# Attention started after the first head quad, with the other projections and the second half interleaved between its matmuls

### Which function is being tuned?

```python
# per core: x [2048, 1024] f32, 16 heads of 64
xn = layernorm(x) * gamma
q, k, v = xn @ Wq, *split(xn @ Wkv)          # [16, 2048, 64] each
q = rotary(q) * 64 ** -0.5
k = rotary(k)
kt = einsum('hnd,hde->hne', k, W_bilinear)
attn = softmax(q @ kt.T)                      # [16, 2048, 2048]
y = layernorm(x + (attn @ v) @ Wo)
y_prev = y shifted down by one token
xr = mu_r * y + (1 - mu_r) * y_prev
xk = mu_k * y + (1 - mu_k) * y_prev
r = sigmoid(xr @ W_r.T)
out = layernorm(y + r * (square(relu(xk @ W_k.T)) @ W_v.T))
```

### What does the change do?

A plan, made when the program is built, lists all work outside attention as jobs in three lists. START runs alone: layernorm and transposes, V for the first eight heads (and part of the rest), and the five items of the first quad (k for all tokens, q for the first 512). DURING runs between attention's matmuls: the other key items and first query items, the rest of V, the query items of the other tokens, and then the second half of each finished group of 512 tokens, for three groups. AFTER is the last group's second half. TensorE's generator `during()` yields after every matmul or pair, and a job advances a plan clock counted in units, by 1/5 of a unit for a matmul of a projection and by 1/2.9 for one of the second half; the other engines take each job on behind the pair of units in which the plan has it end.

Attention's results and sums now have one bank each, and the jobs of DURING the last two banks. The sums are formed by four matmuls of 256 columns on 32 partitions each, in place of two of 512 columns on 64. At a block's end VectorE copies results and sums out, takes the reciprocal of 256 columns in place of 512 and spreads it with eight copies, and GpSimd multiplies. The norms are squared by VectorE, no longer by ScalarE, and the constants are formed for each quad and once for the query items of the other tokens. Layernorm's scaling in the third stage and the mixing products are VectorE's too. Weights of the second half no longer stay in SBUF: they go through four half-matrix buffers and are read anew for each group of tokens. The first stage has 16 buffers for x in place of eight. The diff, cut to its core:

```diff
+ITEMS = []
+for _qd in range(NQD):
+    ITEMS += [("k", _qd, nt) for nt in range(NNT)] + [("q", _qd, 0)]
+for _qd in reversed(range(NQD)):
+    ITEMS += [("q", _qd, nt) for nt in range(1, NNT)]
+NI = len(ITEMS)
...
+def _make_plan():
+    start, first, rest = [], [], []
+    start += [("ln1", 0)] + [("x", 0, ch) for ch in range(NCH)]
+    for nt in range(NNT):
+        if nt + 1 < NNT:
+            start.append(("ln1", nt + 1))
+        start += [("v", tt, 0) for tt in range(4 * nt, 4 * nt + 4)]
+        if nt + 1 < NNT:
+            start += [("x", nt + 1, ch) for ch in range(NCH)]
+    def quad(g):
+        jobs = []
+        for i in range(5):
+            it = 5 * g + i
+            jobs += [("e", it), ("o", it)]
+            if i > 0:
+                jobs.append(("b", it - 1))
+        return jobs
+    def guard(g):
+        return {1: [("sq", "k", 2 * g)],
+                2: [("n", "k", 2 * g), ("sq", "k", 2 * g + 1)],
+                3: [("n", "k", 2 * g + 1), ("sq", "q0", g)],
+                4: [("n", "q0", g)], 7: [("ch", g)]}
+    def weave(jobs, g):
+        out = []
+        extra = guard(g)
+        for k, job in enumerate(jobs):
+            out.append(job)
+            out += extra.get(k + 1, [])
+        return out
+    fill = [("v", tt, 1) for tt in range(NTC)]
+    start += quad(0) + weave(fill[:9], 0)
+    others = []
+    for it in range(20, NI):
+        others += [("e", it), ("o", it)]
+    first += quad(1) + weave(fill[9:] + quad(2), 1)
+    first += weave(quad(3), 2) + weave(others, 3)
+    for pr in range(NPR):
+        first += [("sq", "q1", pr), ("gap", 1.0), ("n", "q1", pr)]
+    first += [("ffn",), ("gap", 4.0), ("ch", NQD)]
+    def ffn(j, gaps):
+        jobs = [("wo", j, h, tt) for h in range(2) for tt in range(4)]
+        jobs += [("gap", 3.0 * gaps), ("ln2", j), ("gap", 3.0 * gaps)]
+        jobs += [("t", j, ch) for ch in range(NCH)]
+        jobs += [("gap", 12.0 * gaps)]
+        jobs += [("k", j, dm) for dm in range(NCH)]
+        jobs += [("gap", 3.0 * gaps)]
+        for h in range(2):
+            for tt in range(4):
+                jobs += [("r", j, h, tt), ("w", j, h, tt)]
+        jobs += [("gap", 2.0 * gaps), ("ln3", j)]
+        return jobs
+    for j in range(NNT - 1):
+        first += [("until", 128.0 * (j + 1) + 8.0)] + ffn(j, 1)
+    rest += ffn(NNT - 1, 0)
+    return start, first, rest
+STEPS = {"x": (0.5,) * 4, "v": (1.0,) * 8, "e": (1.0,) * 8, "o": (1.0,) * 8, "b": (2.0,),
+         "n": (1.0,), "wo": (1.0,) * 8, "t": (0.5,) * 4, "k": (1.0,) * 8,
+         "r": (1.0,) * 8, "w": (1.0,) * 8}
+START, DURING, AFTER = _make_plan()
+def _rate(job):
+    return 5.0 if job[0] in ("v", "e", "o", "b", "n") else 2.9
+def _advance(now, job):
+    if job[0] == "gap":
+        return now + job[1]
+    if job[0] == "until":
+        return max(now, job[1])
+    return now
+GROUP = {}
+_now = 0.0
+for _job in DURING:
+    _now = _advance(_now, _job)
+    GROUP[_job] = int(_now // 2) * 2
+    for _slots in STEPS.get(_job[0], ()):
+        GROUP[_job] = int(_now // 2) * 2
+        _now += _slots / _rate(_job)
+LATE = [job for job in DURING if GROUP[job] >= NU]
+AT_GROUP = {u: [] for u in range(0, NU, 2)}
+for _job in DURING:
+    if GROUP[_job] < NU:
+        AT_GROUP[GROUP[_job]].append(_job)
...
+for _jobs, _banks in ((START, range(8)), (DURING, (6, 7)), (AFTER, (6, 7, 0, 1, 2, 3, 4, 5))):
+    _n = 0
+    for _job in _jobs:
+        if _job[0] in STEPS:
+            for _p in range(2 if _job[0] == "b" else 1):
+                _b = _banks[_n % len(_banks)]
+                _n += 1
+                BANK[(_job, _p)] = _b
+                if _jobs is AFTER and _b < 6 and _last.get(_b) not in AFTER:
+                    BEFORE[(_job, _p)] = ("attention", _b)
+                else:
+                    BEFORE[(_job, _p)] = _last.get(_b)
+                _last[_b] = _job if _job[0] != "b" else _job + (_p,)
...
-    QT = A("QT", [128, 16384], BF16, offset=0)
+    WF = [A(f"WF{i}", [128, 4096], BF16, offset=8192 * i) for i in range(4)]
...
-    PSC = nc.alloc_psum_tensor("psC", [128, 1024], F32)
-    PSD = nc.alloc_psum_tensor("psD", [128, 1024], F32)
+    PSO = nc.alloc_psum_tensor("psO", [128, 512], F32)
+    PSL = nc.alloc_psum_tensor("psL", [128, 512], F32)
+    PSF = nc.alloc_psum_tensor("psF", [128, 512], F32)
+    PSG = nc.alloc_psum_tensor("psG", [128, 512], F32)
...
+            def load_wf(i):
+                src = (wo_h, wo_h, wkf_h, wkf_h, wr_h, wvf_h, wr_h, wvf_h)[i % 8]
+                half = (0, 1, 0, 1, 0, 0, 1, 1)[i % 8]
+                g.dma_start(out=WF[i % 4][:], in_=src[half]).then_inc(s_wf[i % 4], 16)
...
+            def scale(blk):
+                g.wait_ge(f_sp, 8 * blk + 8)
+                g.tensor_tensor(out=cs(QT, blk % NPR, blk // NPR), in0=OST[:], in1=RSP[:],
+                                op=ALU.mult).then_inc(f_ntt, 1)
...
+            for u in range(0, NU, 2):
+                exponentials(u)
+                exponentials(u + 1)
+                for job in AT_GROUP[u]:
+                    on(job)
...
+                elif kind == "t":
+                    _, j, ch = job
+                    i = INDEX[job]
+                    yt = YTB[i % 2]
+                    if i == 0:
+                        v.wait_ge(t_p0, 1)
+                    if i >= 2:
+                        v.wait_ge(t_d, 2 * i - 2)
+                    v.tensor_copy(out=yt[:, 0:1], in_=PRV[:, ch:ch + 1]).then_inc(t_c0, 1)
+                    v.wait_ge(t_ev, i + 1)
+                    for x, mu in enumerate((MUKC, MURC)):
+                        if i > 0:
+                            v.wait_ge(t_d, 2 * i - 1 + x)
+                        v.tensor_scalar_mul(out=TMIX[x][:], in0=yt[:, 1:513],
+                                            scalar1=mu[:, ch:ch + 1]).then_inc(t_m1, 1)
+                    v.wait_ge(t_c0, i + 1)
+                    v.tensor_copy(out=PRV[:, ch:ch + 1], in_=yt[:, 512:513]).then_inc(t_p0, 1)
+                    if ch == 0 and j > 0:
+                        v.wait_ge(k_mm, 8 * j)
+                        v.wait_ge(r_mm, 8 * j)
+                    for x, (mu1, dst) in enumerate(((MUKC2, XK), (MURC2, XR))):
+                        v.wait_ge(t_m1, 2 * i + x + 1)
+                        v.scalar_tensor_tensor(
+                            out=dst[:, 512 * ch:512 * ch + 512], in0=yt[:, 0:512],
+                            scalar=mu1[:, ch:ch + 1], in1=TMIX[x][:], op0=ALU.mult,
+                            op1=ALU.add).then_inc(t_d, 1)
...
+            def release(blk):
+                v.wait_ge(f_pv, NTC * (blk + 1))
+                if blk > 0:
+                    v.wait_ge(f_ntt, blk)
+                v.tensor_copy(out=OST[:], in_=PSO[:]).then_inc(f_oc, 1)
+                v.tensor_copy(out=LST[:], in_=PSL[:, 0:256]).then_inc(f_lc, 1)
+                v.wait_ge(f_lc, blk + 1)
+                v.reciprocal(out=RCP[:], in_=LST[:]).then_inc(f_rc, 1)
+                v.wait_ge(f_rc, blk + 1)
+                for q in range(4):
+                    hh, c0 = q // 2, 256 * (q % 2)
+                    for r in (64 * hh, 64 * hh + 32):
+                        v.tensor_copy(out=RSP[r:r + 32, c0:c0 + 256],
+                                      in_=RCP[32 * q:32 * q + 32, :]).then_inc(f_sp, 1)
...
+            def during():
+                now = 0.0
+                for job in DURING:
+                    if job[0] in STEPS:
+                        yield now
+                        for slots in work(job):
+                            now += slots / _rate(job)
+                            yield now
+                    else:
+                        now = _advance(now, job)
...
             def pv(u):
...
-                if kc == 0 and blk >= 2:
-                    t.wait_ge(f_ntt, blk - 1)
+                if kc == 0 and blk > 0:
+                    t.wait_ge(f_oc, blk)
...
-                for hh in range(2):
-                    ins = t.matmul(OBANK[blk % 2][64 * hh:64 * hh + 64, 512:1024],
-                                   ONES64[:],
...
+            def sums(u):
+                blk, kc = u // NTC, u % NTC
+                if kc == 0 and blk > 0:
+                    t.wait_ge(f_lc, blk)
+                for q in range(4):
+                    ins = t.matmul(PSL[32 * q:32 * q + 32, 0:256], ONES32[:],
+                                   PB[u % 4][:, 256 * q:256 * q + 256],
+                                   start=(kc == 0), stop=(kc == NTC - 1),
+                                   tile_position=(0, 32 * q))
+                ins.then_inc(f_pv, 1)
...
+            for job in START:
+                for _ in work(job):
+                    pass
+            for b in range(6):
+                wait_read(LAST_START[b])
+            other = during()
+            now = next(other)
+            for u in range(0, NU + 2, 2):
+                if u < NU:
+                    qk(u)
+                    qk(u + 1)
```

(182 more changed lines are left out.)

1106 lines of the change are left out of this document (519 added, 587 removed).

### What does the profiler show before the change?

The page is one execution under the profiler, slowest core; times in us unless marked ns, Lnnn a source line. Parts: engine busy times, 40 slices in busy tenths (PEclk is TensorE's granted clock), DMA queues, the critical chain, the costliest instruction groups (busy, mean ns, idle before and its releaser), DMA issues.

```text
span 1118.5 us, 16490 instructions; the slowest of 8 cores (1109.8 to 1118.5 us)
## 1 busy us (share of the span) xinstructions
PE 892.9 (80%) x5207; PEld 367.1 (33%) x5248; DVE 419.3 (37%) x551; ACT 752.7 (67%) x915; POOL 196.7 (18%) x292
## 2 busy tenths in 40 slices
PE   3666995888418888888888888888888998999996
PEld 2333542333102222222222222222223544444542
DVE  3333455555401221221221222222123776645734
ACT  3333123141339999999999999999997277374732
POOL 4131145445330000000000000000000223233231
PEclk9888998889759999999999999999999999999998
DMA  8734021211119300000000000000001820201011
GB/s 191 263 91 70 1 42 38 54 30 28 32 56 160 56 1 1 1 1 1 1 1 1 1 2 1 1 1 1 1 1 29 215 78 1 95 2 76 20 57 76
DMA packets 18474, 49.67 MB, mean 44 GB/s; under 512 B 3928, under 2 KB 8408, under 8 KB 17624
## 3 DMA queue, kind: packets, MB, share of 16 engines
q0 software_dynamic: 6336, 23.33, 10.9%
q1 hardware_dynamic: 12056, 25.29, 6.6%
HBM read 50.97 MB, written 8.39 MB: 53 GB/s over the span
## 4 chain that ended last, share of the span: by engine, by line
ACT 40%; PE 28%; issue 15%; SPq 4%; POOL 4%; DMA 3%; DVE 3%; ACTq 1%; DVEq 0%; POOLq 0%
ACT PBIG L461 36%; SPq L270 4%; PE psA L746 2%; DVE BNS L530 2%; DMA WVB<-wv 2%; POOL EO L367 2%; PE psD L746 2%; PE psC L746 1%; PE psA L888 1%; PE psC L888 1%; PE psB L888 1%; PE psB L877 1%; PE psC L707 1%; PE psD L888 1%; ACT PBIG L438 1%
## 5 line engine op out<-in xcount | busy, mean ns | idle before, releaser
L461 ACT ACTIVATE PBIG<-psA,CVEC 128x1024 bf16<-128x1024 f32 x256 | 285.0, 1113 | 17.2 <-POOL CVEC L374 15.2
L461 ACT ACTIVATE PBIG<-psB,CVEC 128x1024 bf16<-128x1024 f32 x256 | 283.4, 1107 | 0.0
L767 PE MATMUL psB<-QT,KTT 64*128 64x512 bf16 x512 | 101.3, 383 | 92.7 <-ACT PBIG L461 92.7
L595 DVE RECIPROCAL T0A<-psC 128x512 f32<-128x512 f32 x16 | 53.7, 3358 | 211.3 <-PE psC L793 211.3
L595 DVE RECIPROCAL T0B<-psD 128x512 f32<-128x512 f32 x16 | 53.7, 3358 | 196.6 <-PE psD L793 196.6
L767 PE MATMUL psA<-QT,KTT 64*128 64x512 bf16 x512 | 100.6, 390 | 14.7 <-ACT PBIG L461 13.7
L367 POOL TENSOR_TENSOR EO<-TROT,TROT 128x512 bf16<-128x512 f32 x64 | 79.9, 1269 | 110.6 <-DVE TROT L573 80.7
L379 POOL DMA_DIRECT2D WVF<-wvf x4 | 2.1, 538 | 522.2 <-PE psB L767 522.2
L468 ACT ACTIVATE Y<-Y,NM,RS 128x1024 f32<-128x1024 f32 x32 | 39.4, 1248 | 73.7 <-POOL NM L321 73.7
L767 PEld LDWEIGHTS psB<-QT,KTT 64*128 64x128 bf16 x512 | 32.1, 93 | 160.8 <-issue 160.8
L784 PE MATMUL psC<-PBIG,VT 128*64 128x512 bf16 x512 | 80.5, 394 | 0.0
(11 more groups left out here) (176 smaller groups left out, 1279.2 us busy)
## 6 DMA issues: line engine op xcount, KB each, us to landing
XTL<-xres POOLq DMA_DIRECT2D x16, 512.0 KB, 10.5
XRES<-xres SPq DMA_DIRECT2D x16, 512.0 KB, 4.1
out<-Y SPq DMA_DIRECT2D x16, 512.0 KB, 2.6
TAB<-tab SPq DMA_DIRECT2D x4, 1024.0 KB, 12.1
QT<-EO SPq DMA_DIRECT2D x128, 32.0 KB, 1.9
WVB<-wv POOLq DMA_DIRECT2D x2, 1024.0 KB, 19.6
WQK<-wk POOLq DMA_DIRECT2D x4, 512.0 KB, 7.9
WQK<-wq POOLq DMA_DIRECT2D x4, 512.0 KB, 9.1
```

The costliest lines, as they stand in the source:

```text
L461: s.activation(out=PBIG[u % 4][:], in_=SBANK[u % 2][:, :], func=AF.Exp, scale=f32(0.125), bias=CVEC[:, blk:blk + 1]).then_inc(f_exp, 1)
L595: v.reciprocal(out=(T0A, T0B)[par][:], in_=OBANK[par][:, 512:1024]).then_inc(f_rc, 1)
L767: ins = t.matmul(SBANK[u % 2][:, 512 * hh:512 * hh + 512], KTT[64 * hh:64 * hh + 64, 2048 * pr + 128 * kc:2048 * pr + 128 * kc + 128], QT[ ...
```

### How fast was the old version?

| | |
|---|---|
| median of 3 runs | 1122.44 us (1118.81 to 1123.14) |
| the profiled execution | 1120.2 us |
| span of its slowest core | 1118.5 us (cores 1109.8 to 1118.5) |
| TensorE matmul busy | 892.9 us, 80% |
| ScalarE busy | 752.7 us, 67% |
| VectorE busy | 419.3 us, 37% |
| GpSimd busy | 196.7 us, 18% |

### What was expected?

Attention was taken as bound by TensorE while projections fill it, by ScalarE's 1.03 us a unit in the gaps. 145 us ahead, 690 of attention and 100 behind sum to 935 us; predicted 938, range 895 to 990.

### Did it help?

The edit cost 1.4% of the run time.

The kernel takes 1137.01 us (median of 4 runs, 1136.85 to 1137.66) against 1120.86 us before on the same chip: a ratio of 1.0145, with a 95% interval of 1.012 to 1.0169. It is slower, where 938 us and a gain were forecast.

The account below looks back on a forecast made before the run.

Parts of the forecast that it names:

- The two ends: Ahead of and behind attention: first exponential near 145 us, last second half 100 us; together 345 us saved (186 and 159).
- The first exponential: Start of attention: near 145 us, with only half of V and five of 32 rotary items left ahead of it.
- the last second half: Alone behind attention: 14 us of Wo, a 21 us mixing chain, matmuls, norms and waits; 100 us in place of 259.
- The step that failed: Length of attention, 690 us: 176 with projections, 31 for thirty units, about 440 for the other 376, 45 for waits.
- units 0 to 111: Start of attention, 182 us: 106 units with projections bound by TensorE at 1.66 us each, then units at 1.03.
- the other 400: Rest of attention, 465 us: three second halves, 1.21 us a unit where slots are filled and 1.03 in the gaps.
- 45 us were allowed for waits: Inside attention: the single accumulator waits for VectorE's release at 31 block ends, and the two fill banks behind it.
- attention's own matmuls: TensorE inside attention: 0.58 us a unit, as the sums take half the columns.
- The estimate of the gaps: TensorE in attention before the change: 1.4 us of matmuls in a pair's 2.1, idle for the rest.
- The rival I named: Attention: in-order queues lock step at about 1.8 us a unit, over 900 us, about 1,150 in all; slower had chance 0.02.

### Why was the prediction wrong?

**What was right.** The two ends, taken together. The first exponential was forecast at 145 us and came at 128; the last second half, alone behind attention, was put at 100 us and took 110. Together they save 351 us (203 and 148), where the forecast had 345 (186 and 159). That the sum is so close is luck: one term missed by 17 us and the other by 11, in opposite directions.

**The step that failed** is the length of attention, forecast at 690 us and measured at 898, which eats all 351 us and 17 more. In it, units 0 to 111 were put at 182 us and took 330; the other 400 were put at 465 and took 568, and 45 us were allowed for waits in all.

**The main cause.** Attention had too little idle TensorE time for the work that was moved into it, and every wait of that work became a wait of attention. The two parts are of about equal size.

- *More matmuls than room.* In the kernel before, TensorE was idle for 94 of attention's 530 us. Some 283 us of matmuls were moved in (busy time less clock loss: 201 us in units 0 to 111 against 88 with all projections ahead, 490 in the other 400 against 320 with all second halves behind). Counted at full clock, the matmuls of the stage now fill 692 us. With no wait at all, that alone makes it 162 us longer.
- *Waits and clock.* TensorE runs its matmuls in program order, so a planned job that waits holds attention up too. Inside attention it was idle 153 us, and its busy time held another 53 us lost to a lower granted clock, 206 us together.

162 and 206 are the 368 us by which attention grew, against the 351 saved at the ends. Over the whole span TensorE's idle time is 221 us against 226 before: the change removed next to none. Moving the projections shows it directly, on one chip: they cost 194.1 us ahead of attention and 207.2 between its matmuls. Three second halves cost 158.6 us between its matmuls; behind attention, in the kernel before and on another chip, they had cost about 148. The Trainium skill, "TensorE: Matmul & The Clock Gate", Part 2, Step-by-step, says that only weight loads are pulled ahead and matmuls stay in program order; the trace agrees, as TensorE stands still for 28.4 us at one norm matmul while attention's own wait behind it.

**The terms of the sum that were too small.** The forecast's 690 us hold about 590 of matmuls (106 units at 1.66 us, 282 at 1.21, 124 at 0.58) and about 100 in which TensorE idles: the 45 for waits, and 55 in the 124 units that were put at ScalarE's 1.03 us with 0.58 of matmuls. Measured were 692 and 206, so each was some 100 us short.

The main part of the first is attention's own matmuls, put at 0.58 us a unit and measured at 0.76 in pairs filled with planned work. I had halved the sums and left out what each change of tile shape costs. On the 394 units that the plan fills (112 with projections and 94 for each of three second halves) that is 71 us (394 x 0.18). The estimate of the gaps had the same fault: I took 1.4 us of a pair's 2.1, a third idle, while the stage as a whole showed TensorE idle for under a fifth.

**Which waits.** The trace puts the idle 92 us of units 0 to 111 down to norm matmuls that wait for their squares (38), bilinear matmuls that wait for VectorE to read the second of the two banks (25), and banks of the planned work not yet emptied (29). Of the 61 us in the other 400 units, 27 are waits for exponentials and 29 are waits inside the second halves, for banks of the transposes (ScalarE) and of Wo (VectorE) not yet emptied. Three runs on the other chip, each against 1125.8 us, show what parts of it cost:

- With the reciprocal and the spreading copies left out of VectorE's release at a block's end (4.3 of its 5.5 us, in which VectorE reads none of the banks of the planned work) the kernel took 1094.5 us, 31.3 less.
- With the first four weight loads of the second half put behind the last norm it took 1114.9, 10.9 less: 32 KB row copies had stood beside 8 MB of loads and landed after up to 17.5 us in place of 1.9.
- With the rest of V and all that belongs to the quads (their items, bilinear matmuls, norms and constants) put ahead of attention it took 1099.6, 26.2 less. With the other query items and their norms ahead too it took 1110.4, so having those inside is worth 10.8 us.

The three weren't taken together and may overlap, so how much of the 206 us could be taken away stays open. TensorE waited for none of the second half's weight loads in units 112 to 511, so reading them anew cost it nothing directly there.

**The clock.** The lower level was left out of the sum. In the 27 us in which TensorE stood still the granted clock fell to 0.58, and was 0.55 as work came back. On the chip of the first measurement four cores also had 0.81 for some 130 us. Run again on another chip, where no core of the profiled run had that level for more than 16 us, the same kernel took 1125.8 us, 1.003 times the one before (1.0019 to 1.004). So 11 to 13 of the 16 us by which it was slower go with that level, and the missing gain of 180 us doesn't.

**The rival I named,** queues in lock step at 1.8 us a unit throughout and 1,150 us in all, is close to what happened, on average: 898 us over 512 units are 1.75 us each, but not evenly. The stages with projections ran at 2.9 us a unit and those with second halves at 1.4.

### What carries over to other kernels?

Before work is put between the matmuls of a stage that another engine bounds, compare the stage's measured TensorE idle time, not a sum of ideal streams, with the matmul work to be moved: here 94 us stood against 283. Then count each wait of the moved work in full, since an in-order engine passes it on, and look first at what empties its banks. Ahead of attention, on eight banks, the rotary chain ran at 4.1 us an item; inside, on two banks, a key item took 10.0 us, of which some 6.6 are its own matmuls and those of the units between them, and 2.7 two waits for a bank. Moving only jobs that need one bank at a time and have their inputs long before is the part that paid, though little: the 12 query items of the other tokens cost 80 us inside, with their norms, and 92 ahead.

### What was not expected of the hardware?

- A granted clock of 0.81 on four cores of eight, two of each die, for some 130 us in each, in the profiled run; the kernel before showed it for at most 3 us on that chip, and the profiled runs of the changed kernel and its variants on another for at most 17 us in any core. The other three runs on the first chip had six, six and four cores at a mean clock of 0.89 to 0.90, not always the same ones, and the rest at 0.92 to 0.93. Whether the kernel or the chip brings it on stays open. The Trainium skill, "TensorE: Matmul & The Clock Gate", Part 1, Seeing it yourself, tells of a current limit that takes a whole die to 13/16, which is 0.81; the level agrees, but here cores 0 and 1 of one die and 6 and 7 of the other kept 0.97 in the same window.
- Changing between four tile shapes in a pair of units costs TensorE some 0.1 us a change. When the sums went from 64 to 32 columns, the value matmuls before them went from 0.46 us a pair to 0.55, with or without planned work between, which gives back half of what the narrower sums saved (0.52 to 0.34).
- Small copies suffer from large loads of another queue: 1.9 us to land became up to 17.5 us while 137 GB/s were moved and the DMA engines were 0.81 busy.
